# Order of VectorE's prologue work in a LoRA layer plus paged attention kernel: angles, key masks, rope, cached keys

### Which function is being tuned?

```python
# x: (8, 128, 512); 8 batches, 128 tokens each
x = x + lora_linear(x)            # x @ W.T + b + 2 * (x @ A[adapter]) @ B[adapter]
q = rope(rmsnorm(x @ Wq.T) , pos) # 32 heads of 128; pos = seqlen[b] + token
k = rope(rmsnorm(x @ Wk.T) , pos) # 8 key heads, 4 query heads share one
v = x @ Wv.T
k_all = concat(k_cache[block_table], k)      # 512 cached keys (16 pages of 32) + 128 new ones
v_all = concat(v_cache[block_table], v)
scores = q @ k_all.T / sqrt(128); cached keys at or past seqlen[b] are masked with -1e30
x = x + softmax(scores) @ v_all @ Wo.T
```

### What does the change do?

VectorE's angle work becomes 11 operations of full size on one product of all batches, behind the splits of the inputs; the cosine's argument is made from the sine's. The keys' positions are loaded earlier, into another buffer, and permuted right behind the angles; the masks are made two batches at a time between the linear layers. Behind the first projection ScalarE copies and squares queries and keys ahead of the cached keys' high part, VectorE does the whole rope of the queries ahead of the cached keys' turn, and GpSimd the rope and norm of the keys ahead of the third gather. GpSimd's index operations for the other key heads move behind the first step, and the LoRA gathers have a semaphore per batch.

```diff
-        key_t = flat[:, B * HALF:B * HALF + L]
+        key_t = rot[:, 0:L]
-        squares_0 = [rot2[:, h * D:(h + 1) * D] for h in range(1 + REP)]
+        squares_0 = [flat[:, 2 * HID + h * D:2 * HID + (h + 1) * D] for h in range(1 + REP)]
...
@@ SyncE
+            sp.dma_start(key_t, keys).then_inc(keys_in, 16)
             load_wq(0)
             load_wkv(0)
-            sp.wait_ge(a_in, 16 * B)
+            sp.wait_ge(a_in[EARLY - 1], 16)
             sp.dma_start(acc[:, 0:EARLY], x[0:EARLY].rearrange("b t n -> t b n")).then_inc(x_in[0], 16)
             sp.wait_ge(angles_ready, 1)
-            sp.dma_start(key_t, keys).then_inc(keys_in, 16)
             sp.dma_start(xT_b[B - 2], xT[B - 2]).then_inc(xT_in[B - 2], 16)
...
@@ ScalarE
                 if b == B - 3:
-                    cache_hi(0, 0)
                     act.wait_ge(table_step, TABLE_STEPS)
                     copy_q(0)
                     copy_kv(0, 0)
                     square_k(0, 0, squares_0)
                     square_q(0, 0, range(REP), squares_0)
+                    cache_hi(0, 0)
...
@@ VectorE
+            v.memset(mask[:, :, L:NKEY], 0.0).then_inc(masks_ready, 1)
...
-            split_xT(1)
+            for b in range(1, EARLY):
+                split_xT(b)
             quad_pages()
             then(v.tensor_scalar(pos[:], seq_f, part, None, ALU.add))
             dve.wait_ge(consts_in, 32)
-            for b in range(B):
-                then(v.tensor_scalar(theta[:, b], invf_t, pos[:, b:b + 1], None, ALU.mult))
-            for b in range(2, EARLY):
-                split_xT(b)
-            for dst, quarter in ((sin_t, 0.0), (cos_t, 0.25)):
-                then(v.tensor_scalar(turns, theta, 1 / TWO_PI, quarter, ALU.mult, ALU.add))
-                then(v.tensor_scalar(turns, turns, ROUND, None, ALU.add))
-                then(v.tensor_scalar(turns, turns, -ROUND, None, ALU.add))
-                then(v.scalar_tensor_tensor(out=dst, in0=turns, scalar=-float(C1), in1=theta, op0=ALU.mult, op1=ALU.add))
-                then(v.scalar_tensor_tensor(out=dst, in0=turns, scalar=-float(C2), in1=dst, op0=ALU.mult, op1=ALU.add))
-                then(v.scalar_tensor_tensor(out=dst, in0=turns, scalar=-float(C3), in1=dst, op0=ALU.mult, op1=ALU.add))
-                then(v.tensor_scalar(dst, dst, quarter * TWO_PI, None, ALU.add))
-                then(v.tensor_scalar(dst, dst, PI_IN, -PI_IN, ALU.min, ALU.max))
+            then(v.tensor_tensor(theta, invf_t[:, None, :].to_broadcast([P, B, HALF]), pos[:, :, None].to_broadcast([P, B, HALF]), ALU.mult))
+            then(v.tensor_scalar(turns, theta, 1 / TWO_PI, None, ALU.mult))
+            then(v.tensor_scalar(turns, turns, ROUND, None, ALU.add))
+            then(v.tensor_scalar(turns, turns, -ROUND, None, ALU.add))
+            for part_of_turn in (C1, C2, C3):
+                then(v.scalar_tensor_tensor(out=theta, in0=turns, scalar=-float(part_of_turn), in1=theta, op0=ALU.mult, op1=ALU.add))
+            then(v.tensor_scalar(turns, theta, float(np.pi / 2), -TWO_PI, ALU.is_gt, ALU.mult))
+            then(v.scalar_tensor_tensor(out=cos_t, in0=turns, scalar=float(np.pi / 2), in1=theta, op0=ALU.add, op1=ALU.add))
+            then(v.tensor_scalar(sin_t, theta, PI_IN, -PI_IN, ALU.min, ALU.max))
+            then(v.tensor_scalar(cos_t, cos_t, PI_IN, -PI_IN, ALU.min, ALU.max))
...
+            def rope_q1(b):
+                dve.wait_ge(q_copied, 1)
+                dve.wait_ge(table_step, TABLE_STEPS)
+                v.tensor_tensor(heads(rot), heads(qk), cos_q[:, b:b + 1].to_broadcast([P, REP, D]), ALU.mult).then_inc(q_cos, 1)
...
+            permute_keys()
             for b in range(B - 1):
                 if EARLY <= b + 2 < B:
                     split_xT(b + 2)
                 if b:
                     split_x1(b - 1)
                 add_linear(b)
+                if b < 2:
+                    masks((2 * b, 2 * b + 1))
                 if b == 2:
                     split_wq_0()
                     split_wkv(0)
+                if b in (3, 4):
+                    masks((2 * b - 2, 2 * b - 1))
                 if b == B - 3:
-                    transpose_cache(0, 0)
-                    cache_lo(0, 0)
-                    masks(range(0, B // 2))
+                    rope_q1(0)
                     rope_q2(0, 0)
                     rope_q3(0)
                     split_vnew(0, 0)
+                    transpose_cache(0, 0)
+                    cache_lo(0, 0)
             split_q(0)
             split_k(0, 0)
             split_x1(B - 2)
-            masks(range(B // 2, B))
...
@@ GpSimd
             split_v(0, 0)
             pool.wait_ge(vc_ready, 2)
+            rope_k(0, 0)
+            pool.wait_ge(angles_ready, 1)
+            rms_k(0, 0)
+            gather_B(7)
+            rms_q(0, 0)
             pool.wait_ge(k_out[0], 16)
             gather(2)
-            gather_B(7)
-            rope_q1(0, 0)
-            pool.wait_ge(angles_ready, 1)
-            rope_k(0, 0)
-            rms_k(0, 0)
-            rms_q(0, 0)
-            for g in range(1, HK):
-                q.tensor_scalar(idx[:, g], idx_f[:], float(g * PAGES * QUADS), 1.0, ALU.add, ALU.mult).then_inc(idx_step, 1)
```

More of the change, by code:

```diff
@@ L215, in cond_resid_kernel @@
         bias_in = sem("bias_in")
-        a_in = sem("a_in")
+        a_in = [sem(f"a_in{b}") for b in range(B)]
         b_in = [sem(f"b_in{slot}") for slot in range(NB)]
@@ L237, in cond_resid_kernel @@
         pos_permuted = sem("pos_permuted")
+        masks_ready = sem("masks_ready")
         ones_ready = sem("ones_ready")
@@ L393, in _ @@
             sp.wait_ge(lin_done, B)
+            sp.wait_ge(masks_ready, 1 + B)
             load_wo(0)
@@ L419, in lora_h @@
                 pe.wait_ge(xT_in[b], 16)
-                if b == 0:
-                    pe.wait_ge(a_in, 16 * B)
+                pe.wait_ge(a_in[b], 16)
                 for k in range(KT):
@@ L901, in _ @@
-            v.memset(minus_half[:], -0.5).then_inc(angles_ready, 1)
-            def masks(batches):
[L904 to L909, removed]
+            then(v.tensor_tensor(theta, invf_t[:, None, :].to_broadcast([P, B, HALF]), pos[:, :, None].to_broadcast([P, B, HALF]), ALU.mult))
@@ new lines, in _, with permute_keys @@
+            then(v.tensor_scalar(sin_t, theta, PI_IN, -PI_IN, ALU.min, ALU.max))
+            then(v.tensor_scalar(cos_t, cos_t, PI_IN, -PI_IN, ALU.min, ALU.max))
+            v.memset(minus_half[:], -0.5).then_inc(angles_ready, 1)
+            def permute_keys():
+                dve.wait_ge(keys_in, 16)
+                for t in range(CT):
+                    v.tensor_copy(key_pos[:, t * P:(t + 1) * P].rearrange("p (i t r) -> p i t r", i=PGRP, t=CT),
+                                  key_t.rearrange("p (t i r q) -> p i t r q", t=CT, i=PGRP, q=CT)[:, :, :, :, t]).then_inc(pos_permuted, 1)
@@ L910, in masks @@
+            def masks(batches):
+                dve.wait_ge(pos_permuted, CT)
                 for b in batches:
-                    then(v.tensor_scalar(mask[:, b, 0:L], key_pos, seq_f[:, b:b + 1], MASKED, ALU.is_ge, ALU.mult))
-                then(v.memset(mask[:, batches[0]:batches[-1] + 1, L:NKEY], 0.0))
+                    v.tensor_scalar(mask[:, b, 0:L], key_pos, seq_f[:, b:b + 1], MASKED, ALU.is_ge, ALU.mult).then_inc(masks_ready, 1)
             def split_wq_0():
@@ L948, in _ @@
             LOW, HIGH = slice(0, HALF), slice(HALF, D)
+            def rope_q1(b):
+                dve.wait_ge(q_copied, 1)
+                dve.wait_ge(table_step, TABLE_STEPS)
+                v.tensor_tensor(heads(rot), heads(qk), cos_q[:, b:b + 1].to_broadcast([P, REP, D]), ALU.mult).then_inc(q_cos, 1)
             def rope_q2(a, b):
                 dve.wait_ge(q_copied, a + 1)
-                if a == 0:
-                    dve.wait_ge(sq_q_ready, REP)
                 if a:
@@ L989, in maximum @@
                     dve.wait_ge(rs_q_ready, s + 1)
+                if s == 0 and h == 0:
+                    dve.wait_ge(masks_ready, 1 + B)
                 dve.wait_ge(scores_done, s * REP + h + 1)
@@ L1121, in gather, with gather_A @@
                                      in_offset=bass.IndirectOffsetOnAxis(ap=idx[:, s // B, s % B:s % B + 1], axis=0)).then_inc(kv_in[s % 2], 16)
+            def gather_A(batches):
+                for b in batches:
+                    q.indirect_dma_start(out=a_b[:, b].rearrange("p t r -> p (t r)"), out_offset=None, in_=lora_A,
+                                         in_offset=bass.IndirectOffsetOnAxis(ap=a_idx[:, b:b + 1], axis=0)).then_inc(a_in[b], 16)
             def gather_B(b):
@@ L1149, in rope_k @@
                 pool.wait_ge(k_copied, a + 1)
-                if a == 0:
-                    pool.wait_ge(sq_k_ready, 1)
                 q.tensor_tensor(rot[:, n], qk[:, n], cos_k[:, b], ALU.mult).then_inc(k_rope_step, 1)
@@ L1199, in _ @@
             pool.wait_ge(idx_ready, 1)
[L1200 to L1204, removed]
```

(12 more changed lines are left out.)

### What does the profiler show before the change?

How to read it: one execution, slowest core, us unless ns; L and a number is a source line. 1 busy time by engine, 2 the same in 40 slices (tenths; PEclk the granted TensorE clock), 3 DMA queues, 4 the chain that set the end, 5 groups by cost and what they waited for, 6 DMA issues and landing times.

```text
span 1139.9 us, 20010 instructions
## 1 busy us (share of the span) xinstructions
PE 1126.7 (99%) x6663; PEld 992.8 (87%) x6663; DVE 887.2 (78%) x2127; ACT 807.4 (71%) x2098; POOL 815.5 (72%) x1087
## 2 busy tenths in 40 slices
PE   8989999999999999999999999999999999999998
PEld 6578888888888888888888888888888888888887
DVE  6688778777887778777788787787877878777776
ACT  4367777777777777777777777787777777777665
POOL 6767767867777777776787677777677767776752
PEclk9989999999999999999999999999999999999999
DMA  7533314522334321532233232353225323323310
GB/s 241 138 111 93 66 47 112 126 50 66 75 99 105 75 65 47 149 93 48 65 111 99 69 74 67 83 129 75 52 61 148 84 47 75 87 64 73 75 56 29
DMA packets 193103, 97.78 MB, mean 86 GB/s; under 512 B 138468, under 2 KB 175844, under 8 KB 191976
## 3 DMA queue, kind: packets, MB, share of 16 engines
q1 hardware_dynamic: 183128, 62.15, 22.6%
q0 software_dynamic: 9728, 34.08, 10.3%
q10 hardware_dynamic: 144, 0.26, 0.1%
HBM read 77.60 MB, written 18.87 MB: 85 GB/s over the span
## 4 chain that ended last, share of the span: by engine, by line
PE 94%; DVE 2%; POOL 1%; DMA 1%; ACT 1%; issue 1%; SPq 0%; DVEq 0%; POOLq 0%
PE ps_r L329 13%; PE ps_r L330 13%; PE ps_r L331 13%; PE ps_s L561 12%; PE ps_s L329 7%; PE ps_s L330 7%; PE ps_s L331 7%; PE ps_o L329 6%; PE ps_o L331 6%; PE ps_o L330 6%; PE ps_r L482 2%; PE ps_r L487 1%; DMA ring_in<-xT 1%; DMA ring_in<-WT 0%; PE ps_r L445 0%
## 5 line engine op out<-in xcount | busy, mean ns | idle before, releaser
L722 ACT ACTIVATE prob<-prob,neg_max,rs 128x640 f32<-128x640 f32 x256 | 236.4, 924 | 135.1 <-DVE neg_max L997 135.1
L991 DVE CUSTOM_DVE_ANT_0 prob<-ps_s,mask 128x640 f32<-128x640 f32 x256 | 209.2, 817 | 114.4 <-PE ps_s L331 106.9
L1138 POOL TENSOR_SCALAR prob<-prob,inv_sum 128x640 f32<-128x640 f32 x191 | 217.2, 1144 | 51.9 <-DVE inv_sum L1002 49.4
L850 DVE TENSOR_TENSOR pT_lo<-ps_s,pT_hi 128x512 fp32r<-128x512 f32 x252 | 161.7, 684 | 23.6 <-ACT pT_hi L735 23.6
L735 ACT ACTIVATE pT_hi<-ps_s 128x512 fp32r<-128x512 f32 x252 | 137.0, 598 | 43.2 <-PE ps_s L561 43.2
L561 PEld LDWEIGHTS ps_s<-eye,prob 128*128 128x128 f32 x1260 | 145.2, 140 | 17.7 <-issue 0.8
L329 PE MATMUL ps_s<-kT_hi,qT_hi 128*128 128x320 f32 x512 | 158.8, 310 | 0.3 <-DVE qT_lo L850 0.3
L561 PE MATMUL ps_s<-eye,prob 128*128 128x128 f32 x1260 | 158.3, 273 | 0.1
L330 PE MATMUL ps_s<-kT_lo,qT_hi 128*128 128x320 f32 x512 | 158.3, 309 | 0.0
L331 PE MATMUL ps_s<-kT_hi,qT_lo 128*128 128x320 f32 x512 | 158.1, 309 | 0.0
L1142 POOL TENSOR_SCALAR ssb<-ss 128x4 f32<-128x4 f32 x64 | 23.1, 361 | 150.1 <-ACT b_all L695 150.1
(11 more groups left out here) (211 smaller groups left out, 3041.1 us busy)
## 6 DMA issues: line engine op xcount, KB each, us to landing
k_bounce<-kv_raw SPq DMA_DIRECT2D x64, 256.0 KB, 2.6
k_blocks<-k_bounce SPq DMA_DIRECT2D x256, 64.0 KB, 4.2
ring_in<-wqkv SPq DMA_DIRECT2D x8, 1024.0 KB, 7.5
ring_in<-wo SPq DMA_DIRECT2D x8, 1024.0 KB, 6.5
wkv_raw<-wqkv SPq DMA_DIRECT2D x8, 512.0 KB, 5.6
out<-acc SPq DMA_DIRECT2D x7, 256.0 KB, 2.7
ring_in<-WT SPq DMA_DIRECT2D x4, 256.0 KB, 4.7
acc<-x SPq DMA_DIRECT2D x1, 1024.0 KB, 5.5
```

The lines of the kernel that those rows point to most:

```text
L722: nc.scalar.activation(prob[:, h], prob[:, h], ACT.Exp, scale=rs[:, b % 2, h:h + 1], bias=neg_max[:, h:h + 1], accum_out=row_sum[:, h:h + ...
L850: return v.tensor_tensor(dst, whole, hi.bitcast(F32), ALU.subtract)
L991: v.tensor_tensor_reduce(out=prob[:, h].rearrange("p (a n) -> p a n", a=2), in0=ps_s[:, 2 * (h % 2):2 * (h % 2) + 2, 0:NH], in1=mask[:, b] ...
L1138: q.tensor_scalar(prob[:, h], prob[:, h], inv_sum[:, h:h + 1], 1.0, ALU.mult, ALU.mult).then_inc(prob_pool, 1)
```

### How fast was the old version?

| what | value |
|---|---|
| median of 3 runs | 1141.64 us (1140.94 to 1141.75) |
| profiled execution, its time and its span | 1141.71 us, span 1139.9 us |
| TensorE busy | 1126.7 us (99%) |
| VectorE busy | 887.2 us (78%) |
| ScalarE busy | 807.4 us (71%) |
| GpSimd busy | 815.5 us (72%) |
| mean granted TensorE clock | 0.995 |
| chain that ended last | PE 94%; DVE 2%; POOL 1%; DMA 1%; ACT 1%; issue 1% |

### Faster or slower?

New time over old: 0.9963, so close to no change.

The changed kernel takes 1136.88 us (median of 6 runs, 1136.75 to 1138.87) against 1141.67 us (6 runs, 1139.69 to 1142.50): a ratio of 0.9963 with a 95% interval of 0.9953 to 0.9974, or 4.8 us less. The profiled execution took 1136.75 us with a span of 1135.0 us, 4.9 us less than the span before. The time lies inside the forecast range, 2.3 us above the likeliest time.

What follows compares the result with a forecast made beforehand. TensorE, busy for 99% of the span, was taken to bound the kernel, so only its prologue waits could come back: 2.5 + 4.5 = 7 us, about 1134.6 us, range 1131.5 to 1138.0.

Steps and rivals of the forecast that it cites:

- The linear layers: Prologue: third input's split ahead of the angle products removes TensorE's 2.1 us wait and some reduced clock; 2.5 us gained.
- The stretch before the query transposes: Prologue: rope starts about 7 us earlier, TensorE's 5.3 us wait mostly goes, some wait remains; 4.5 us gained.
- a wait that would remain: Between query transposes and query split: the cached keys' turn and split, now there, should still cause some wait.
- What left the stretch: VectorE, 50.61 to 58.10 us: turning and splitting cached keys, permutation and four masks ahead of the rope cost TensorE 5.3 us.
- The masks in the gaps: Prologue: the second four masks go into gaps between the linear layers; before, they delayed only a maximum TensorE didn't await.
- The load of that input, which the forecast watched: Last input's load, 6.34 us on the chain: the linear layers release its issue, so it moves along with their gain.
- The way to a slower kernel: First two steps: second batch's key blocks and third gather both land late, VectorE stalls, gain is eaten; about 1143 us.
- GpSimd's moved work: GpSimd: the index operations and the gather that it now does later should find idle time; no size given.
- Late key blocks: Second batch: its key blocks can be loaded only after the first turn, which is now later against the scores.

### Why was the prediction right, and where a step failed?

The direction held, and the measured gain was 4.8 us where 7 us were forecast. The main cause of the gain: TensorE lost less time in the first 75 us. A wait of 2.1 us in the linear layers and the half clock behind it are gone (3.84 us at the first LoRA product), and so is most of a wait of 5.3 us before the query transposes, which now start 7.73 us earlier. Putting the old angle work back alone brought the kernel to 1142.7 us, a ratio to the original of 1.0009 (0.9999 to 1.0020): with permutation and masks moved ahead of the linear additions, the gain can't do without the shorter angle work.

**The linear layers, forecast at 2.5 us.** The third input's split was to go ahead of the angle products, and with it the 2.1 us wait (which lay ahead of the third layer, not in the first as the forecast put it) and some of the half clock behind it. The size came out right, the first projection starts 2.85 us earlier, but in part by luck. Behind the first four layers the lead was 3.84 us, and 1 us of it went into waits that the forecast had not counted: 0.77 us for the load of x and 0.51 us for a split held behind two masks, against one of 0.41 us before. The reason was incomplete too. The forecast counted on the lead passing through; in the traces it did so only where TensorE kept its clock there. With the new angle work alone in the kernel before, the linear layers ended 3.7 us earlier as well, but the first addition then waited for the load of x, TensorE's clock fell to 0.50, and the kernel took 1143.22 us, nothing gained. In the changed kernel the load of x is issued 1.6 us earlier, as it waits for four gathers and not for eight, TensorE waits 0.77 us, and the clock stays at 1.00. That the earlier load is what keeps the clock up was not tried by itself, and it is not enough in every execution: with permutation and masks moved back and the load as early, one had a wait of 0.94 us there and a clock of 0.50 behind it. The Trainium skill (TensorE: Matmul & The Clock Gate, "What's actually happening") says that the slow clock is the default and that activity releases the fast one; the traces agree in direction, with 0.50 behind the 5.28 us wait and 1.00 where TensorE kept working.

**The stretch before the query transposes, forecast at 4.5 us.** This is the step that failed, a term that was mis-sized: the 5.3 us wait was to go with the work moved out of the stretch, less 0.8 us for a wait that would remain. The transposes did lose the wait, 5.28 to 0.39 us. But the cached keys' turn, moved behind the rope, now holds ScalarE, whose next copies wait in the same queue: 1.27 us before the key transpose and 1.47 us before the seventh transposes, and with them half clock over the scores of two heads, where it was one head before. Of the 7.73 us of lead at the query transposes 2.8 us were lost so; by the last LoRA output of the first step 4.94 us were left, and this term was worth 4.94 - 2.85 = 2.1 us. With only the split of the turned keys moved behind those copies the kernel took 1135.15 us, 1.7 us less (1.4 us when each is set against the runs of the kernel before that were taken with it). The forecast had named the wait, and gave the clock no price in this stretch.

**What left the stretch.** The forecast said that turn, permutation and masks together cost the 5.3 us, and took their removal as one gain. They are in good part substitutes for each other: with the turn back in front of the rope the kernel took 1137.76 us, with permutation and masks back 1137.65 us, and against the runs of the kernel before that were taken with them they still gain 3.6 and 3.2 us of the 4.8. TensorE was ready only 5.3 us earlier, as the forecast said, and past that other waits end last. The stretch pays without the new angle work too: with the old one put back, the sixth LoRA output came 3.7 us later than before the change, and the query transposes 1.7 us earlier.

**The masks in the gaps.** The forecast said that the second four masks would go into gaps between the linear layers. They did not fit: beside GpSimd's table products the last two took 6.67 us where two took 0.98 us at the start of the linear layers, and held the last input's split by 4.3 us. The load of that input, which the forecast watched, was issued 2.85 us earlier, as forecast, and had landed before the split could start. Moving these two masks behind the prologue's last split gave 1135.38 us, 1.5 us less (1.2 us by the runs taken with each). The Trainium skill (SBUF — State Buffer, "Who interferes with whom") says that a VectorE copy or tensor-scalar operation from SBUF to SBUF can take the ports that it shares with GpSimd, and that whoever comes second is blocked until the other is done. The trace agrees that the mask waits, and one mask waited out four table products, not one, while a subtraction with one operand in PSUM took its usual 0.69 us at 33.45 us beside the same kind of product.

**The way to a slower kernel, and GpSimd's moved work.** Late key blocks were the named danger. They did not stall VectorE: the second turn starts at 59.95 us, right behind the maximum ahead of it, and the third at 80.28 us, right behind a split. GpSimd's seven index operations (1.86 us) ended 0.40 us before its next operand came, so they found idle time as forecast.

Whether the two repairs (the split of the turned keys later, the last two masks later) add up was not tried. Alone, the first removed the 1.27 us wait before the key transpose and the second cut it to 0.35 us, so a full sum is not to be expected.

### What carries over to other kernels?

Follow a lead along the queue of the limiting engine, point by point, and ask at each point which wait ends there next; two long waits on one path are not a sum, and an operation that moves behind a wait moves onto another engine's queue. Count a wait of TensorE in the start of a kernel with the half clock that may follow it. Before filling VectorE's gaps, look at what GpSimd does in them: an operation of 0.5 us alone took 0.8 to 5.9 us there.

### What did the runs show of the hardware that was not expected?

- A VectorE mask operation (0.47 us at the fastest) waited through GpSimd's whole row of back-to-back table products: 5.91 us from 40.12 us on, past four of 1.24 to 1.28 us each, without getting in between two of them. That is not so in every row: the two masks at 34.66 us, beside the four products from 32.32 to 38.08 us, took 0.83 and 1.53 us and ended at 35.49 and 36.94 us, inside the row. What makes the difference stays open.
- Behind TensorE waits of 2.0 to 2.8 us in the linear layers, the granted clock was 0.50 for some 3 to 7 us. In the kernel before that cost 1.7 us behind a wait of 2.1 us; it can cost more than the wait: with the new angle work alone, the lead was 1.56 us when the wait of 2.04 us had ended (24.86 against 26.42 us), and a loss of 1.08 us at the sixth LoRA output, 2.6 us worse.
